# Token routing worked in pairs of 128-token tiles instead of one tile at a time

## The diff under test

The loop goes over 16 pairs of tiles. DVE's small steps (square, part, rstd, the peak, the mask, the sums, the weights) take both tiles in one instruction; the places are still picked with one instruction per tile and choice, 16 in a pair, and the next pair's norm steps stand among them. The division by the softmax sum before the choice is gone: the 8 best are found among the exponentials, and the sum enters the weights' denominator. TensorE's and ScalarE's orders follow the pairs. POOL waits for both tiles of a pair before it sends either; the number of scatters, their shape and the four buffers stay. `x3` and `r3` get four buffers instead of two. The overflow is decided after tile 28 instead of 29.

```diff
-T0 = 29
+T0, TURN = 29, 28
...
-    STEPS = 9
+    STEPS = 7
     SLOTS = 4
+    PAIRS = NT // 2
+    LATE = TURN // 2
...
+            def turn_x(p):
+                for h in range(2):
+                    pe.wait_ge(x3_ready.sem, x3_ready.at(2 * p + h))
+                    if p and not h:
+                        pe.wait_ge(xT_ev.sem, xT_ev.at(p - 1))
+                    for k in range(KD):
+                        last = nc.tensor.transpose(ps_x[:, KD * h + k, :], x3[:, (2 * p + h) % SLOTS, k * P:(k + 1) * P], idn[:, :])
                 last.then_inc(tx.sem, 1)
 
+            def logits(p):
+                pe.wait_ge(xT_ev.sem, xT_ev.at(p))
+                if p:
+                    pe.wait_ge(ex_done.sem, ex_done.at(2 * p - 1))
+                for h in range(2):
+                    for k in range(KD):
+                        last = nc.tensor.matmul(ps_g[:, h, 0:EXPERTS], xT[:, h, k, :], w_g[:, k, :], start=k == 0, stop=k == KD - 1)
                 last.then_inc(lg.sem, 1)
 
             def overflow():
...
+            def places(p):
+                if p == LATE:
                     overflow()
+                pe.wait_ge(mask_ready.sem, mask_ready.at(p))
+                if p:
+                    pe.wait_ge(dest_ready.sem, dest_ready.at(p - 1))
+                    pe.wait_ge(counted.sem, counted.at(p - 1))
+                for h in range(2):
+                    spot = ps_p[:, h * EXPERTS:(h + 1) * EXPERTS]
+                    nc.tensor.matmul(spot, before_sb[:, :], chosen[:, p % 2, h, :], start=True, stop=False)
+                    if h:
+                        nc.tensor.matmul(spot, ones[:, :], chosen[:, p % 2, 0, :], start=False, stop=False)
+                    last = nc.tensor.matmul(spot, ones[:, :], macc[:, :], start=False, stop=True)
+                last.then_inc(pos_ps.sem, 1)
...
+            for p in range(-1, PAIRS):
+                if p >= 0:
+                    places(p)
+                if p + 1 < PAIRS:
+                    turn_x(p + 1)
+                if p + 2 < PAIRS:
+                    turn_attn(2 * p + 4)
+                if p + 1 < PAIRS:
+                    logits(p + 1)
+                if p + 2 < PAIRS:
+                    out_proj(2 * p + 4)
+                    turn_attn(2 * p + 5)
+                    out_proj(2 * p + 5)
...
+            def inv_std(p):
+                act.wait_ge(aggr.sem, aggr.at(p))
+                if p:
+                    act.wait_ge(newton.sem, newton.at(p - 1))
+                nc.scalar.activation(log[:, :], mv[:, p % 2, :, 1], ACT.Ln, bias=eps_sb[:, :]).then_inc(log_done.sem, 1)
+                act.wait_ge(log_done.sem, log_done.at(p))
+                nc.scalar.activation(guess[:, :], log[:, :], ACT.Exp, scale=-0.5).then_inc(guessed.sem, 1)
...
+            for p in range(-1, PAIRS):
+                if p + 1 < PAIRS:
+                    take_x(p + 1)
+                if p + 2 < PAIRS:
+                    take_attn(2 * p + 4)
+                if p + 1 < PAIRS:
+                    exps(p + 1)
+                    spread(2 * p + 2)
+                if p + 2 < PAIRS:
+                    take_attn(2 * p + 5)
+                if p + 1 < PAIRS:
+                    spread(2 * p + 3)
+                if p + 2 < PAIRS:
+                    inv_std(p + 2)
...
-            for t in range(NT):
-                pool.wait_ge(copied.sem, copied.at(t))
-                pool.wait_ge(dest_ready.sem, dest_ready.at(t))
+            for p in range(PAIRS):
+                pool.wait_ge(copied.sem, copied.at(2 * p + 1))
+                pool.wait_ge(dest_ready.sem, dest_ready.at(p))
                 pool.sem_inc(seen.sem)
-                s = t % SLOTS
-                for k in range(TOPK):
-                    pool.indirect_dma_start(out=xs, out_offset=bass.IndirectOffsetOnAxis(ap=dest[:, s, k:k + 1], axis=0),
-                                            in_=xe[:, s, k, :], in_offset=None).then_inc(sent[s].sem, 16)
+                for s in (2 * p % SLOTS, 2 * p % SLOTS + 1):
+                    for k in range(TOPK):
+                        pool.indirect_dma_start(out=xs, out_offset=bass.IndirectOffsetOnAxis(ap=dest[:, s, k:k + 1], axis=0),
+                                                in_=xe[:, s, k, :], in_offset=None).then_inc(sent[s].sem, 16)
...
+            def choose(p):
+                dve.wait_ge(ex_done.sem, ex_done.at(2 * p + 1))
+                for h in range(2):
+                    last = nc.vector.max(top[:, h, :], ex[:, h, :])
+                last.then_inc(step.sem, 1)
+                after(p, 1)
+                for h in range(2):
+                    last = nc.vector.match_replace(rest[:, h, :], top[:, h, :], ex[:, h, :], -1.0)
+                last.then_inc(step.sem, 1)
+                for h in range(2):
+                    last = nc.vector.max_index(idx[:, h, :], top[:, h, :], ex[:, h, :])
+                last.then_inc(step.sem, 1)
+                after(p, 2)
+                nc.vector.tensor_scalar(chosen[:, p % 2, :, :], rest[:, :, :], -1.0, None, ALU.is_equal).then_inc(mask_ready.sem, 1)
+                nc.vector.reduce_sum(tsum[:, :], top[:, :, :], axis=mybir.AxisListType.X).then_inc(step.sem, 1)
+
+            def choose_total(p):
+                s, prev = 2 * p % SLOTS, 2 * (p - 1) % SLOTS
+                after(p, 4)
+                nc.vector.scalar_tensor_tensor(denom[:, :], esum[:, :], 1e-20, tsum[:, :], ALU.mult, ALU.add).then_inc(step.sem, 1)
+                nc.vector.tensor_copy(idx_f[:, :, :], idx[:, :, :])
+                if p >= 2:
+                    for q in (s, s + 1):
+                        dve.wait_ge(sent[q].sem, sent[q].at(p // 2 - 1))
+                nc.vector.tensor_scalar(rank_of[:, s:s + 2, :], rank_of[:, prev:prev + 2, :], float(2 * P * TOPK), None, ALU.add)
+
+            def choose_share(p):
+                after(p, 5)
+                nc.vector.reciprocal(share[:, :, 0], denom[:, :]).then_inc(step.sem, 1)
+
+            def choose_weights(p):
+                s = 2 * p % SLOTS
+                after(p, 6)
+                nc.vector.tensor_tensor(xe[:, s:s + 2, :, DM + 1], top[:, :, :], share[:, :, :].to_broadcast((P, 2, TOPK)),
+                                        ALU.mult).then_inc(step.sem, 1)
...
+            def open_send(p):
+                if p == LATE:
                     overflow()
+                dve.wait_ge(step.sem, step.at(p))
+                dve.wait_ge(pos_ps.sem, pos_ps.at(p))
+                nc.vector.tensor_tensor(both[:, :], chosen[:, p % 2, 0, :], chosen[:, p % 2, 1, :], ALU.add).then_inc(summed4.sem, 1)
+                if p >= LATE:
+                    spilled(p)
+
+            def picks(p, first, end):
+                ranks = pos if p >= LATE else ranks_of(p)
+                for n in range(first, end):
+                    h, k = divmod(n, TOPK)
+                    last = nc.vector.scalar_tensor_tensor(junk[:, h, k, :], iota_sb[:, :], idx_f[:, h, k:k + 1], ranks[:, h, :],
+                                                          ALU.is_equal, ALU.mult, accum_out=dest_f[:, h, k:k + 1])
+                if end == 2 * TOPK:
+                    last.then_inc(picked.sem, 1)
+
+            def close_send(p):
+                s = 2 * p % SLOTS
+                dve.wait_ge(picked.sem, picked.at(p))
+                nc.vector.tensor_copy(dest[:, s:s + 2, :], dest_f[:, :, :]).then_inc(dest_ready.sem, 1)
+                dve.wait_ge(summed4.sem, summed4.at(p))
+                nc.vector.tensor_tensor(macc[:, :], macc[:, :], both[:, :], ALU.add).then_inc(counted.sem, 1)
+
+            for t in range(2):
+                add_sums(t)
+            for t in range(2):
+                add_stats(t)
+            add_moments(0)
+            for p in range(-1, PAIRS):
+                if p >= 0:
+                    open_send(p)
+                    picks(p, 0, 6)
+                if p + 1 < PAIRS:
+                    norm_square(p + 1)
+                if p >= 0:
+                    picks(p, 6, 10)
+                if p + 1 < PAIRS:
+                    norm_part(p + 1)
+                if p >= 0:
+                    picks(p, 10, 13)
+                if p + 1 < PAIRS:
+                    norm_rstd(p + 1)
+                if p >= 0:
+                    picks(p, 13, 2 * TOPK)
+                if p + 1 < PAIRS:
+                    norm_rows(2 * p + 2)
+                if p >= 0:
+                    close_send(p)
+                if p + 1 < PAIRS:
+                    norm_rows(2 * p + 3)
+                if p == -1:
                     dve.wait_ge(consts.sem, 16 * NCONST)
+                if p + 1 < PAIRS:
+                    peak(p + 1)
+                    choose(p + 1)
+                if p + 2 < PAIRS:
+                    add_sums(2 * p + 4)
+                if p + 1 < PAIRS:
+                    choose_total(p + 1)
+                if p + 2 < PAIRS:
+                    add_sums(2 * p + 5)
+                if p + 1 < PAIRS:
```

(184 more changed lines are left out.)

64 lines of the change are left out of this document (13 added, 51 removed).

## The computation

```python
x = _layernorm(x + attn_out @ Wo)                       # 4096 x 256
logits = x @ gate_w.T                                   # 64 experts
scores = softmax(logits, axis=-1)
topk_w, topk_ids = lax.top_k(scores, 8)
topk_w = topk_w / (topk_w.sum(axis=-1, keepdims=True) + 1e-20)
flat_ids = topk_ids.reshape(-1)
sort_idx = argsort(flat_ids)
sorted_tokens = x[sort_idx // 8]                        # 32768 rows, grouped by expert
# then the experts' FFN on the grouped rows, and the weighted sum of 8 rows per token
```

## The kernel as it stood

| | |
|---|---|
| time, median of 3 | 4893.26 us |
| the profiled execution's own time | 4895.32 us |
| its span in the trace | 4893.5 us |
| TensorE's mean granted clock | 0.952 of full |
| busy: PE, DVE, ACT, POOL | 87%, 71%, 57%, 38% of the span |
| POOL in the routing: 256 scatters | 246.9 us busy, 115.5 us idle before them |
| busy from 3680 to 3880 us: PE, DVE, ACT, POOL | 140.61, 115.11, 77.18, 151.86 us of 200 |

### Profiler output for the unedited kernel

One profiled execution on the slowest core, in us unless ns is written; L12 is line 12 of the kernel. 1 busy time (PEld: TensorE's weight loads), 2 busy tenths in 40 slices (PEclk: granted clock), 3 DMA queues, 4 the chain that ended last, 5 costly groups with the idle time before them and its releaser, 6 DMA issues. The chain is left out here.

```text
span 4893.5 us, 82054 instructions
## 1 busy us (share of the span) xinstructions
PE 4277.7 (87%) x19990; PEld 2998.9 (61%) x19991; DVE 3472.9 (71%) x7241; ACT 2794.0 (57%) x6563; POOL 1868.0 (38%) x1544
## 2 busy tenths in 40 slices
PE   7888888789998979999999999999977659999960
PEld 3333333346665558888888888888866537777740
DVE  6999999943433868888888888888865623333348
ACT  7777777512221048888888888888853324444420
POOL 5999988700000021212121212212137743333347
PEclk8999999999999989999999999999998879999985
DMA  1000000021102541202121221112145445545558
GB/s 44 13 13 13 13 13 9 9 98 43 42 14 77 180 111 28 60 26 53 26 52 29 57 51 28 51 27 55 32 127 189 166 132 154 158 150 157 157 170 300
DMA packets 308604, 382.80 MB, mean 78 GB/s; under 512 B 123411, under 2 KB 238995, under 8 KB 302373
## 3 DMA queue, kind: packets, MB, share of 16 engines
q1 hardware_dynamic: 235428, 262.85, 18.0%
q0 software_dynamic: 26112, 73.44, 4.2%
q10 hardware_dynamic: 46944, 45.16, 3.4%
HBM read 228.20 MB, written 153.11 MB: 78 GB/s over the span
## 5 line engine op out<-in xcount | busy, mean ns | idle before, releaser
L1688 DVE TENSOR_TENSOR probsT<-ps_t,probsT 128x512 fp32r<-128x512 f32 (+3 forms) x1280 | 779.3, 609 | 137.7 <-ACT probsT L1628 116.2
L1628 ACT ACTIVATE probsT<-ps_t 128x512 fp32r<-128x512 f32 (+3 forms) x1280 | 686.6, 536 | 255.8 <-PE ps_t L1476 230.7
L1620 ACT ACTIVATE probs<-ps_s,negm 128x512 f32<-128x512 f32 (+3 forms) x1297 | 812.4, 627 | 29.3 <-DVE negm L1681 28.3
L1488 PE MATMUL ps_o<-probsT,vbuf 128*128 128x512 f32 (+3 forms) x2560 | 815.2, 402 | 6.9 <-ACT folding L1634 6.3
L1463 PE MATMUL ps_s<-kbuf,qbuf 128*128 (+1 forms) x2602 | 769.6, 380 | 59.0 <-ACT probs L1620 31.2
L1668 DVE TENSOR_REDUCE pmax<-ps_s 128x1 f32<-128x512 f32 (+3 forms) x1301 | 777.0, 600 | 50.1 <-PE ps_s L1463 25.7
L1476 PE MATMUL ps_t<-idn,probs 128*128 128x128 f32 x4352 | 694.9, 275 | 13.9 <-DVE probsT L1688 13.9
L502 POOL TENSOR_TENSOR dBx<-u,b_all 128x1024 f32<-128x1024 f32 x255 | 612.1, 2412 | 96.9 <-DVE h L598 67.5
L1476 PEld LDWEIGHTS ps_t<-idn,probs 128*128 128x128 f32 x4352 | 517.4, 142 | 134.8 <-DVE probsT L1688 40.8
L1571 POOL CAST qbuf<-qstage 128x512 fp32r<-128x512 f32 x132 | 81.2, 615 | 1274.0 <-DMA qstage<-q_scr 764.0
L1463 PEld LDWEIGHTS ps_s<-kbuf,qbuf 128*128 128x128 f32 x2602 | 447.0, 190 | 178.6 <-issue 65.4
(11 more groups left out here) (271 smaller groups left out, 6934.9 us busy)
## 6 DMA issues: line engine op xcount, KB each, us to landing
xr<-xs ACTq DMA_DIRECT2D x294, 136.0 KB, 2.2
parts<-y SPq DMA_DIRECT2D x36, 1024.0 KB, 4.9
qstage<-q_scr SPq DMA_DIRECT2D x528, 64.0 KB, 2.0
w_gu<-W_guT SPq DMA_DIRECT2D x64, 384.0 KB
q_scr<-rot SPq DMA_DIRECT2D x64, 256.0 KB, 2.9
attn<-ostage SPq DMA_DIRECT2D x128, 128.0 KB, 2.0
at<-attn SPq DMA_DIRECT2D x32, 512.0 KB
w_d<-W_downT SPq DMA_DIRECT2D x64, 192.0 KB
```

Source lines behind the costliest of these rows:

```text
L1488: last = nc.tensor.matmul(ps_o[:, lo:], vbuf[:, kb, :, :], probsT[:, g % SLOTS, part, lo:], start=kb == 0 and part == 0, stop=kb == BAND * ...
L1620: nc.scalar.activation(probs[:, k, at:at + n, :], ps_s[:, u % RING, 0:n * P], ACT.Exp, bias=negm[:, tile, :], accum_out=sums[:, s, j, c:c ...
L1628: nc.scalar.activation(probsT[:, g % SLOTS, 0, lo:], ps_t[:, t % 2, lo:], ACT.Copy).then_inc(high_t.sem, 1)
L1688: nc.vector.tensor_tensor(probsT[:, g % SLOTS, 1, lo:], ps_t[:, t % 2, lo:], probsT[:, g % SLOTS, 0, lo:].bitcast(F32), ALU.subtract).then ...
```

## Timing with the edit

About level: a run takes 0.16% more time than it did.

The kernel in pairs takes 4902.13 us, the median of 40 runs (4896.75 to 4906.96). Beside it the kernel before took 4894.98 us, also the median of 40 (4888.27 to 4898.27). The ratio is 1.0016, with a 95% interval from 1.0011 to 1.0020: 7.2 us slower, less than two parts in a thousand.

A forecast was written before the change was run, and what follows sets the result against it. The prediction took POOL's scatters as the bound, so only the first scatter's start counts: 7.4 us later plus about 1 us of clock, 8 us in all, 4893.3 + 8 = 4901.3 us; predicted 4901 us, range 4894 to 4909 us.

The forecast's parts named there:

- my 8 us: At the first scatter: 7.4 us later start plus about 1 us of clock, 8 us in all, added to 4893.3 us.
- POOL bounds the stage: Mid-stage: 256 scatters, one every 1.27 us, 10.1 us a tile, are the bound; DVE's saved small steps are worth nothing.
- The first scatter comes later: Stage start: the first scatter needs two tiles, so the places stand near 3637.3 us instead of 3629.9.
- 7.4 us from the order of the work: First pair: projections 2 and 3, DVE's statistics and sixteen picks put the places 7.4 us later.
- the projections of the next two tiles in program order: Before the first pick: projections of tiles 2 and 3 end near 3631 us, DVE's statistics of them near 3633.
- sixteen picks for eight: First pair on DVE: sixteen picks with norm steps among them take some 4.3 us, where eight took 1.7 us.
- The clock's 1 us: First pair: TensorE's gaps while the pair is normalised may cost about 1 us of clock.
- Enough room after the first pair: Later pairs: buffer free about 2.5 us into POOL's 20.2, some 7 us of DVE work, ready about 10 us early.
- The plan at the end: Stage end: plan done at 3938.3 us, 17 us ahead of the last scatter; the pair shortens that lead without using it up.

## Looking back

### Why the prediction was right

I had forecast 4901 us in a range from 4894 to 4909 us; 4902.13 was measured, against 4894.98 for the kernel before. What was forecast was a small loss at the start of the stage and nothing anywhere else, and that is what happened. The closeness of the number owes something to luck: my 8 us, a sum of 8.4 rounded down, stood on a first median of 4893.3 us, and 7.2 us were added to one of 4895.0. Point by point:

**POOL bounds the stage, so DVE's saved steps are worth nothing in the middle.** Right. The 256 scatters took 323.6 us from first to last before and 323.8 us after, while DVE's busy time fell from 3472.9 to 3422.5 us. Put the other way, the kernel before with its picks made twice, 32 us more of DVE work in every 200, took 4893.41 us against 4894.18. The Trainium skill says, in "Perfetto Trace Analysis", section "What DMA-bound means", that where the issuing engine's track is solid with DMA slices, that window is the generation of descriptors and not the movement of data. The trace agrees as far as it shows: POOL's track is slices of 0.96 us with 0.30 us between them, and from 3680 to 3880 us the DMA engines are busy for 0.55 of the time before and 0.56 after.

**The first scatter comes later.** This is the main cause of the measured 7.2 us: POOL now waits for two tiles' places, and the order of the work puts the next pair's projections ahead of them. POOL's first scatter started 38.4 us into the stage before and 46.4 us after, 8.0 us later, and every other part of the span differs by 0.2 us or less but for the start of the stage. That start was 2.2 us earlier after; it lay anywhere from 3588.7 to 3592.6 us in the six traces, so it is no work of the change. I had 7.4 us from the order of the work and 1 us for the clock. Two runs show it as a cause. In the kernel before with nothing changed but that POOL waits for both tiles of a pair, the first scatter came 6.7 us later and the time rose by 6.7 us, to 4900.92. In the changed kernel with a pair's places and picks put ahead of the next pair's second projection, the first scatter came 6.5 us earlier than in the changed kernel, and the time fell to 4896.33 us, 2.2 us above the kernel before and within the measurement's uncertainty of it.

**Where the delay comes from.** I had named two things, the projections of the next two tiles in program order and sixteen picks for eight. Both are in the trace: 5.0 us of the delay lie between the end of the second projection and that of the fourth, and 2.3 us behind it. DVE had made the choice of the first pair and then idled 4.73 us for a projection that the first pair does not need.

**The clock's 1 us.** The mechanism is there. TensorE idled 3.33 us while the pair was normalised, and in the 4 us after that the granted clock was 0.57, against 1.00 in the kernel before from 3611.7 to 3626.6 us, where single tiles kept TensorE busy. The eight transposes of the attention output took 1.91 us instead of 1.04 and the pair's logits 1.75 us, where one tile's took 0.56 before. My 1 us came from no row; the rows now allow an estimate. From the pair's turning (3617.14 us) to the next projection (3621.00 us) 3.86 us passed, and at the pace of before it would have been about 2.4: twice 0.22 us for turning x, 0.87 for the eight transposes and twice 0.56 for the logits. So the clock's part is about 1.4 us, an estimate that no run tested by itself, and about 6.6 us are left for the order and the picks, for which I had 7.4. The two errors nearly cancel, which is luck. The Trainium skill has in "Perfetto Trace Analysis", section "Matmul Optimizations", that the engine scales its power with its use and matmuls should run back to back; the granted clock behind the gap agrees with that, though the trace shows no power.

**Enough room after the first pair, 10 us by my sum.** No pair came too late, but the reason I gave holds only for the middle of the stage: there places stood ready at 3807.1 us for the pair that POOL began at 3819.4 us, 12.3 us ahead. For the pair right behind the first it was wrong. Its places were cast at 3655.12 us and POOL took it up at 3657.19 us, 2.1 us later, of which 1.3 us pass between the cast and the scatter in any case (3635.44 to 3636.71 us for the first pair): the room was 0.8 us and not 10. That it was enough was luck. My sum counted from a buffer that comes free, and missed how long a pair's own chain had become. Where no buffer held it back, at the start of the stage, places came every 6.32 us before, which is 12.6 us for two tiles, and after the change the second pair's came 19.7 us behind the first's and the third's 18.4 us behind those, against the 20.2 us that POOL needs. The row of before that follows the cast at 3629.71 us, and then the changed kernel's rows, of DVE and of POOL:

```profile
3636.03 0.17 DVE L2211 CAST dest<-dest_f 128x8 int32<-128x8 f32 x1
```

```profile
3655.12 0.16 DVE L2260 CAST dest<-dest_f 128x16 int32<-128x16 f32 x1
...
3673.52 0.16 DVE L2260 CAST dest<-dest_f 128x16 int32<-128x16 f32 x1
```

```profile
3657.19 0.96 POOL L2118 DMA_INDIRECT xs<-xe,dest  x1 [0.30 <-issue]
```

Fewer and larger steps made DVE less busy and the chain from pair to pair longer, for now TensorE waits about 4.5 us for the normalised pair, DVE about 4 us for the logits and 4.7 us for the next projection, with no other tile between. With a pair's places and picks put ahead of the next pair's second projection the first three pairs' places came 17.1 and 17.0 us apart, still well over 12.6, so the order explains only a small part of this. The changed kernel with its picks made twice shows what that is worth: with 50 us more of DVE work POOL ran dry before every pair from the second to the fifteenth and the kernel took 4933.08 us, 31 us more, where single tiles took the same extra work for nothing. A lead of 12.3 us was not room for longer steps; only 1.8 us a pair were. The lead had grown by such small steps, from 2.1 us at the second pair to 3.9 at the third and so on to mid-stage.

**The plan at the end.** I had it 17 us ahead of the last scatter before and expected that lead to shrink. It did not: the plan's store was issued at 3938.42 us before and at 3941.79 us after, 16.2 and 18.8 us ahead of the last scatter's start. Either way it was off the path.

### What to carry to other kernels

Find the engine that beats without a gap before counting another's saved instructions: here POOL's scatters followed each other every 1.27 us in single tiles and in pairs, with 115 or 87 us of DVE work in 200, and only the start of the first one was for sale. Working in larger units delays that first one, so look at what the order puts between the first unit's last input and its first output; moving the next unit's second projection behind it gave back 5 of 7 us. Judge slack by the cycle that the producers reach when nothing throttles them (12.6 against 18.4 us here, where POOL takes 20.2), not by their busy time or by how early they stand ready in mid-stage.

### What the runs showed of the hardware

The granted clock fell from 1.00 to 0.57 in the 4 us behind a gap of 3.3 us on TensorE, and was back at 1.00 in the 9 us after. These are the windows of PE after (stretch, length, busy us and instructions, granted clock, DMA share, GB/s):

```profile
3613.80:3617.00 3.20, 0.01 (x1) 1.00 0.00 0
3617.00:3621.00 4.00, 3.86 (x21) 0.57 0.71 202
3621.00:3630.00 9.00, 8.20 (x43) 1.00 0.25 87
```

POOL's beat of 0.96 us busy and 0.30 us idle for a scatter of 128 rows was in mid-stage the same with DVE busy for 87, 115 and 147 us of 200, but for single scatters of up to 1.09 us. At the end of the stage, in the time of DVE's steps over 336 columns for the plan, three scatters in a row took 1.07, 1.07 and 1.31 us in the changed kernel, and single ones up to 1.13 us before. That these steps are the cause was not tested. The longest of them after:

```profile
3941.23 1.31 POOL L2118 DMA_INDIRECT xs<-xe,dest  x1 [0.30 <-issue]
```
